# Two-expert tiles in a mixture-of-experts kernel: order of row fetch, column copy, name-table loads and slot map

**Trace summary.** The page is one execution under the profiler, slowest core; times in us unless marked ns, Lnnn a source line. Parts: engine busy times, 40 slices in busy tenths (PEclk is TensorE's granted clock), DMA queues, the critical chain, the costliest instruction groups (busy, mean ns, idle before and its releaser), DMA issues.

```text
span 424.5 us, 8740 instructions
## 1 busy us (share of the span) xinstructions
PE 375.4 (88%) x2757; PEld 346.5 (82%) x2758; DVE 273.3 (64%) x606; ACT 227.5 (54%) x501; POOL 213.9 (50%) x263
## 2 busy tenths in 40 slices
PE   8999999999999999899999494893856938999995
PEld 7878899999999989899998494683745827997995
DVE  5799889889889869889988343330322403454376
ACT  2774646465564668767885363350433404566750
POOL 5567676887877427757322364143350443452300
PEclk9999999999999999989999989796996979999999
DMA  7970000000002941089013522055351461448197
GB/s 228 298 256 1 13 26 15 22 28 12 25 15 77 355 198 31 3 270 359 20 28 123 176 84 66 25 166 171 129 167 50 149 198 34 152 126 346 56 350 240
DMA packets 40093, 54.00 MB, mean 127 GB/s; under 512 B 9594, under 2 KB 30524, under 8 KB 39292
## 3 DMA queue, kind: packets, MB, share of 16 engines
q1 hardware_dynamic: 35504, 44.08, 32.2%
q0 software_dynamic: 4480, 9.49, 6.8%
q10 hardware_dynamic: 76, 0.02, 0.0%
HBM read 39.54 MB, written 13.91 MB: 126 GB/s over the span
## 4 chain that ended last, share of the span: by engine, by line
PE 50%; DMA 14%; DVE 11%; issue 10%; POOL 6%; ACT 6%; SPq 2%; DVEq 0%; ACTq 0%; POOLq 0%
PE psum L1424 9%; PE psum L1468 9%; PE psum L1531 6%; PE psum L1671 5%; PE psum L1769 4%; PE psum L1508 4%; DMA rows_mixed<-y_rows,table_mixed 4%; POOL xsl L851 3%; DMA y_rows<-ybuf 3%; PE psum L1384 3%; DMA y_tok<-ysl,table 3%; DMA y_got<-y_tok 2%; POOL y_tok L858 2%; DMA wq_sb<-in_L_xattn_Wq 2%; PE psum L1816 2%
## 5 line engine op out<-in xcount | busy, mean ns | idle before, releaser
L858 POOL DMA_INDIRECT y_tok<-ysl,table x32 | 32.4, 1012 | 84.2 <-ACT ysl L1167 79.4
L2344 DVE TENSOR_TENSOR xsT_lo<-psum,xsT_hi 128x512 fp32r<-128x512 f32 x12 | 8.3, 692 | 64.2 <-ACT xsT_hi L1173 64.2
L851 POOL DMA_INDIRECT xsl<-y_rows,table x32 | 31.2, 974 | 36.0 <-PE psum L1531 11.8
L824 POOL DMA_INDIRECT names<-named,pos x32 | 35.9, 1122 | 16.5 <-issue 7.6
L779 POOL TENSOR_TENSOR Eb<-Eb,rinv 128x512 f32<-128x512 f32 x32 | 33.5, 1065 | 11.6 <-DVE rinv L2031 11.6
L1212 ACT ACTIVATE hr<-psum,b_cur 128x256 f32<-128x256 f32 x48 | 20.1, 470 | 27.8 <-PE psum L1769 13.5
L1769 PE MATMUL psum<-xsT_hi,w_cur 128*128 128x256 f32 x192 | 31.7, 287 | 0.0
L2398 DVE TENSOR_TENSOR hr_lo<-hr,hr_hi 128x512 fp32r<-128x512 f32 x24 | 16.6, 692 | 23.4 <-ACT hr_hi L1225 23.3
L1769 PEld LDWEIGHTS psum<-xsT_hi,w_cur 128*128 128x128 f32 x192 | 26.3, 191 | 4.8 <-issue 4.8
L1044 ACT ACTIVATE yTb<-psum 128x256 f32<-128x256 f32 x16 | 6.2, 384 | 42.5 <-PE psum L1488 42.5
L1531 PE MATMUL psum<-sw_hi,early_hT_hi 128*128 128x256 f32 x96 | 25.7, 298 | 2.9 <-DVE xs_all L2188 2.7
(11 more groups left out here) (305 smaller groups left out, 1262.0 us busy)
## 6 DMA issues: line engine op xcount, KB each, us to landing
w_raw<-in_L_ffn_w SPq DMA_DIRECT2D x2, 4096.0 KB, 16.1
w_mixed<-in_L_ffn_w SPq DMA_DIRECT2D x16, 512.0 KB, 4.8
y_got<-y_tok SPq DMA_DIRECT2D x8, 512.0 KB, 8.5
sw_raw<-in_L_ffn_sw SPq DMA_DIRECT2D x2, 1024.0 KB
y_rows<-ybuf SPq DMA_DIRECT2D x16, 128.0 KB, 1.7
sw_lo_kept<-sw_lo SPq DMA_DIRECT2D x1, 2048.0 KB, 8.6
sw_hi_kept<-sw_hi SPq DMA_DIRECT2D x1, 2048.0 KB, 21.7
sw_hi<-sw_hi_kept SPq DMA_DIRECT2D x2, 1024.0 KB, 6.6
```

The costliest lines, as they stand in the source:

```text
L824: nc.gpsimd.indirect_dma_start(names, bass.IndirectOffsetOnAxis(ap=pos[:, k, t:t + 1], axis=0), named[:, k, t, :], None).then_inc(scattere ...
L851: nc.gpsimd.indirect_dma_start(into[:, s % 2, :], None, y_rows, bass.IndirectOffsetOnAxis(ap=table[:, s, 0:1].bitcast(I32), axis=0)).then_ ...
L858: nc.gpsimd.indirect_dma_start(y_tok, bass.IndirectOffsetOnAxis(ap=table[:, s, 1:2].bitcast(I32), axis=0), ysl[:, s % 2, :], None).then_in ...
```

**Starting point.**

| | before |
|---|---|
| median of three runs | 426.9 us |
| profiled execution, its own time | 426.51 us |
| its span in the profile | 424.5 us |
| TensorE busy (share of the span) | 375.4 us (88%) |
| VectorE / ScalarE / GpSimd busy | 273.3 / 227.5 / 213.9 us |
| mean granted TensorE clock | 0.959 |

**Reference program.**

```python
B, N, D, H, E, S, HID, TOP_K = 2, 1024, 256, 16, 8, 2, 512, 2
x = x + tanh(g_xattn) * cross_attention(layernorm(x), ctx)        # 16 heads of 64, 64 context rows
y = layernorm(x)                                                  # 2048 tokens
shared = (sum over s of gelu(y @ sw1[s] + sb1[s]) @ sw2[s] + sb2[s]) / S
gates = y @ router_w + router_b
topv, topi = top_k(gates, 2); probs = softmax(topv)
expert_e(y) = gelu(y @ w1[e] + b1[e]) @ w2[e] + b2[e]
x = x + tanh(g_ffn) * (shared + sum over the two chosen experts of prob * expert(y))
```

**Change tried.** SyncE loads the names of all slots in one run, without waiting for tiles to be turned, the mixed tiles' names after the first six, and only then the mixed tiles' weights; GpSimd's gathers wait for batches of these loads (0, 1, 2, 3, 4 to 11, 12 to 31). GpSimd gathers the rows of mixed tile m after its work of double 2m-1 instead of 2m, and does not wait any more for a mixed scatter to land. The mixed output tile moves from the place of the turned columns to that of the hidden rows (`h_mixed`), so SyncE loads the next bias into `h_mixed` after the mixed scatter has landed, behind the second weights. ScalarE copies a mixed tile's columns before the pair's columns instead of after the second GELU. VectorE computes the half-slot part of the slot map in three pieces between the hidden parts of shared sub-step 2, so that the whole map is complete there and the accumulations of sub-step 1 come before it.

```diff
--- before.py
+++ after.py
@@ -67,6 +67,7 @@
 NAME_TILES = (E - 1) * NT + TOK * TOPK // P + E - 1
 NAME = 3
 IN_FLIGHT = 4
+TABLE_BATCHES = (0, 1, 2, 3, 4, 12, SLOT_TILES)
 COPIES = 3
 GAP = 32
 BLOCKS = P // GAP
@@ -146,7 +147,7 @@
         h_mixed = at_words("h_mixed", [P, HID], AT_LATE_Y)
         rows_mixed = at_words("rows_mixed", [P, D], AT_LATE_Y + HID)
         x_mixed = at_words("x_mixed", [P, KD, P], AT_LATE_Y + HID + D)
-        y_mixed = at_words("y_mixed", [P, D], AT_LATE_Y + HID + D)
+        y_mixed = at_words("y_mixed", [P, D], AT_LATE_Y)
         assert HID + 2 * D <= (NSUB - EARLY) * KD * SUB and AT_W2_HI + W_WORDS <= AT_LATE_Y
         sw1_s = [v[:, 0:SW_WORDS].rearrange("p (s k n) -> p s k n", s=S, k=KD) for v in sw_s]
         sw2_s = [v[:, SW_WORDS:].rearrange("p (m n) -> p m n", m=SHC) for v in sw_s]
@@ -325,15 +326,15 @@
         summed = sem("summed")
         NAMES_MADE = 5 + 2 * TOPK
         ROWS_CLEARED, NO_NAMES_MADE, VBD_CLEARED = NAMES_MADE + 2, NAMES_MADE + 5, NAMES_MADE + 6
-        table_loaded = [sem(f"table_loaded{i}") for i in range(IN_FLIGHT)]
+        table_loaded = [sem(f"table_loaded{i}") for i in range(len(TABLE_BATCHES) - 1)]
         got = [sem(f"got{i}") for i in range(NT // GROUP_OUT)]
         xsl_loaded = [sem(f"xsl_loaded{i}") for i in range(2)]
         xsl2_loaded = [sem(f"xsl2_loaded{i}") for i in range(2)]
         half_used, sw_moved, late_kept, y_late_back, sw1_back, sw2_back = (
             sem(n) for n in ("half_used", "sw_moved", "late_kept", "y_late_back", "sw1_back", "sw2_back"))
-        tm_loaded, rm_loaded, w1m_loaded, w2m_loaded, pe_mixed, act_mixed, hm_ready, ym_stored, y_mixed_free = (
+        tm_loaded, rm_loaded, w1m_loaded, w2m_loaded, pe_mixed, act_mixed, hm_ready, ym_stored = (
             sem(n) for n in ("tm_loaded", "rm_loaded", "w1m_loaded", "w2m_loaded", "pe_mixed", "act_mixed", "hm_ready",
-                             "ym_stored", "y_mixed_free"))
+                             "ym_stored"))
         TURNED, HIDDEN, TURNED_BACK, GIVEN = range(1, 5)
         ACT_FREE, ACT_COLUMNS, ACT_GELU, ACT_OUT = 1, 2, 3, 4
         w1_moved = sem("w1_moved")
@@ -448,6 +449,11 @@
             return 2 <= d < DOUBLES and d % 2 == 0
 
         HS_TURNS = DOUBLE0
+
+        def batch_of(s):
+
+            n = max(i for i, first in enumerate(TABLE_BATCHES[:-1]) if first <= s)
+            return n, TABLE_BATCHES[n + 1] - TABLE_BATCHES[n]
 
         def experts(eng):
 
@@ -599,10 +605,12 @@
                     sp.wait_ge(pe_mixed, (m - 1) * 4 + GIVEN)
                 chosen_experts = experts_of(m)
                 for a, e in enumerate(chosen_experts):
+                    sp.dma_start(w2_mixed[:, a, :, :], w2[at(e)].rearrange("e (m p) n -> p (e m) n", p=P)
+                                 ).then_inc(w2m_loaded, 16)
+                if m:
+                    sp.wait_ge(ym_stored, 16 * m)
+                for a, e in enumerate(chosen_experts):
                     sp.dma_start(h_mixed[halves[a], :], b1[at(e)].rearrange("e n -> (e n)").partition_broadcast(HALF)
-                                 ).then_inc(w2m_loaded, 16)
-                for a, e in enumerate(chosen_experts):
-                    sp.dma_start(w2_mixed[:, a, :, :], w2[at(e)].rearrange("e (m p) n -> p (e m) n", p=P)
                                  ).then_inc(w2m_loaded, 16)
 
             def bring_back(part, lo, done):
@@ -614,27 +622,19 @@
             sp.wait_ge(scattered, 16 * TOPK * NT)
             regs = [sp.alloc_register(f"names{n}") for n in range(IN_FLIGHT)]
             for s in range(SLOT_TILES):
-                if s == IN_FLIGHT:
+                if s == DOUBLE0:
                     for m in range(MIXED):
                         load_mixed_names(m)
-                if s == DOUBLE0:
-                    load_mixed_first(0)
-                    load_mixed_second(0)
-                for m in range(1, MIXED):
-                    if s == 4 * m + tile_of(3):
-                        load_mixed_first(m)
-                    if s == 4 * m + tile_of(4):
-                        load_mixed_second(m)
-                if s == SLOT_TILES - 2:
-                    sp.wait_ge(pe_mixed, (MIXED - 1) * 4 + GIVEN)
-                    bring_back(0, False, sw1_back)
                 n = s % IN_FLIGHT
-                if s >= IN_FLIGHT:
-                    sp.wait_ge(xt_psum, s - IN_FLIGHT + 1)
                 sp.load(regs[n], name_tile[0:1, entry(s):entry(s) + 1])
                 row = sp.snap(regs[n], min_val=0, max_val=NAME_TILES - 1)
                 sp.dma_start(table[:, s, :], name_tiles[at(row)].rearrange("a p c -> p (a c)")
-                             ).then_inc(table_loaded[n], 16)
+                             ).then_inc(table_loaded[batch_of(s)[0]], 16)
+            for m in range(MIXED):
+                load_mixed_first(m)
+                load_mixed_second(m)
+            sp.wait_ge(pe_mixed, (MIXED - 1) * 4 + GIVEN)
+            bring_back(0, False, sw1_back)
             sp.wait_ge(ym_stored, 16 * MIXED)
             sp.dma_start(yT_late, yT_kept[:, :]).then_inc(y_late_back, 16)
             sp.wait_ge(h_psum, SINGLE1)
@@ -834,7 +834,8 @@
 
             def gather(s):
 
-                pool.wait_ge(table_loaded[s % IN_FLIGHT], 16 * (s // IN_FLIGHT + 1))
+                n, tables = batch_of(s)
+                pool.wait_ge(table_loaded[n], 16 * tables)
                 if s == 0:
                     pool.wait_ge(sh_lo, (EARLY - 1) * PAIRS + 1)
                     pool.wait_ge(first_pair_used, 1)
@@ -860,7 +861,7 @@
 
             def gather_mixed(m):
 
-                pool.wait_ge(tm_loaded, 32 * (m + 1))
+                pool.wait_ge(tm_loaded, 32 * MIXED)
                 if m:
                     pool.wait_ge(pe_mixed, (m - 1) * 4 + TURNED)
                 else:
@@ -874,10 +875,7 @@
                 pool.wait_ge(act_mixed, m * 3 + ACT_OUT)
                 nc.gpsimd.indirect_dma_start(y_tok, bass.IndirectOffsetOnAxis(ap=table_mixed[:, m, 1:2].bitcast(I32), axis=0),
                                              y_mixed[:, :], None).then_inc(ym_stored, 16)
-                pool.wait_ge(ym_stored, 16 * (m + 1))
-                pool.sem_inc(y_mixed_free, 1)
-
-            pool.sem_inc(y_mixed_free, 1)
+
             for kept in y_kept:
                 pool.wait_ge(kept, 16 * NT // 2)
             gather(0)
@@ -910,8 +908,8 @@
                         gather(tile_of(d + 3) + n)
                     if d + 3 == DOUBLES:
                         gather(SINGLE1 + n)
-                if d % 2 == 0 and d // 2 < MIXED:
-                    gather_mixed(d // 2)
+                if d % 2 and (d + 1) // 2 < MIXED:
+                    gather_mixed((d + 1) // 2)
             for s in range(SINGLE1 + 1, SLOT_TILES):
                 if s + 2 < SLOT_TILES:
                     gather(s + 2)
@@ -1228,14 +1226,14 @@
                 gelus(0)
                 if u == 1:
                     mixed_gelu(j)
+                if u == 0:
+                    mixed_columns(j)
                 if d == DOUBLES - 1:
                     turned(SINGLE1, 0)
                 else:
                     turned_wide(s + 2, 1 - par)
                 kept(0)
                 gelus(1)
-                if u == 0:
-                    mixed_columns(j)
                 kept(1)
                 if d == DOUBLES - 1:
                     turned(SINGLE1 + 1, 1)
@@ -1247,7 +1245,6 @@
             def mixed_columns(m):
 
                 act.wait_ge(pe_mixed, m * 4 + TURNED)
-                act.wait_ge(y_mixed_free, m + 1)
                 nc.scalar.activation(x_mixed[:, :, :], bank[XM_BANK][:, 0:D].rearrange("p (k n) -> p k n", k=KD), ACT.Copy
                                      ).then_inc(act_mixed, 1)
 
@@ -2243,42 +2240,59 @@
             link(nc.vector.tensor_scalar(unused[:, 1, :], two_u[:, :], -1.0, float(NT), ALU.mult, ALU.add))
             link(nc.vector.tensor_scalar(unused[:, 0, :], tiles_e[:, :], -1.0, float(NT), ALU.mult, ALU.add))
             link(nc.vector.tensor_tensor(unused[:, 0, 0:E - 1], unused[:, 0, 0:E - 1], two_u[:, 1:E], ALU.add))
-            link(nc.vector.tensor_tensor(unused[:, 2, 0:E - 1], tiles_e[:, 1:E], tiles_e[:, 0:E - 1], ALU.subtract))
-            link(nc.vector.tensor_scalar(unused[:, 2, 0:E - 1], unused[:, 2, 0:E - 1], float(NT), None, ALU.add))
-            parts = ((slice(0, SINGLE_SLOTS), ends_s[:, 0:E - 1]), (PAIR_SLOTS, in_pairs[:, PADE:PADE + E - 1]),
-                     (HALF_SLOTS, odd_halves[:, 0:E - 1]))
+            whole = slice(0, PAIR_SLOTS.stop)
+            parts = ((slice(0, SINGLE_SLOTS), ends_s[:, 0:E - 1]), (PAIR_SLOTS, in_pairs[:, PADE:PADE + E - 1]))
             for part, stops in parts:
                 size = part.stop - part.start
                 link(nc.vector.tensor_tensor(passed[:, part, :], iota_slot[:, part].unsqueeze(2).broadcast_to([P, size, E - 1]),
```

(51 more changed lines are left out.)

**Effect.** The edit saved 8.1% of the run time.

The changed kernel takes 392.74 us (median of four runs, 392.24 to 393.78) against 426.97 us before; the ratio is 0.919, with a 95% interval of 0.915 to 0.923. The forecast was 401 us, range 393 to 412: the direction was right, but the gain of 34.2 us is larger than the 27.8 us of the sum, and the time lies just under the range. The profiled execution took 392.24 us, its span is 390.3 us.

What follows compares the result with a forecast made beforehand. No engine is full in the double-tile stage; TensorE's wait for two-expert rows ends last. The sum 20.4 + 4.7 + 4 + 3.5 + 2.7 - 7.5 = 27.8 us gave 399, marked to 401 us, range 393 to 412.

Steps and rivals of the forecast that it cites:

- Rows of two-expert tiles 1 to 3: Double-tile stage: fetched after the odd double, three of TensorE's four waits for these rows go, worth 20.4 us.
- the clock: Double-tile stage: the clock that TensorE's idle stretches cost comes back in part, about 4 us in all.
- The late bias: Mixed tiles: next bias load waits for the mixed store to land; charged 2.5 us for each of three tiles, 7.5 us.
- Name tables ahead of the weights: At L1634: the 5.5 us wait shrinks, counted as 3.5 us since gather 4 now waits for a batch of eight.
- Columns copied ahead of the pair's: At L1816: the earlier copy removes most of a 4.7 us wait; the sum counts 4.7 us.
- Slot map in three pieces: At L1531: with the map of halves out from ahead of the additions, the 2.7 us there go.
- The slower outcome of about 430 us: Later slot map delays second weights and name scatters eight microseconds each, bias wait takes each tile's gain; slower chance 0.03.
- mark-down from 399 to 401 us: Whole kernel: the summed forecast of 399 us was set to 401 us, as gains rarely all arrive.

**Why the prediction was right in direction and too small in size.**

The main cause of the measured gain is the earlier fetch of the two-expert tiles' rows, one double ahead of their turn: with that fetch alone put back to its old place the kernel took 413.44 us instead of 392.74 us, so 20.7 of the 34.2 us hang on it. It needs the moved output for this: made alone in the kernel before, the earlier fetch gave 11.4 us. The name tables ahead of the weights are the second cause: made alone in the kernel before, they took it from 427.98 to 418.3 us.

Point by point:

- **Rows of two-expert tiles 1 to 3, 20.4 us forecast, and the clock, about 4 us: right.** TensorE's waits for these rows fell from 26.8 us in four to 6.0 us in one, that of tile 0, whose fetch has not moved. In the two pairs of doubles between the turns of tiles 1 and 3 the granted clock rose from 0.87 to 1.00 and TensorE's busy time fell from 19.4 to 17.6 us each; behind the turn of tile 3 it fell by 1.6 us more, 5.3 us together. In the pair behind tile 0 the clock stayed at 0.87. Undoing the fetch cost 20.7 us net of the late bias of 2.4 to 3.7 us (below), for which TensorE then does not wait: 23 to 24 us together, against 24.4 us forecast.
- **The fetch needs the output's new place: not seen.** The prediction counted the new place only as a cost. With the earlier fetch alone in the kernel before, the gain was 11.4 us: TensorE then waited 12.2 us for the columns, which share a place with the output of the tile before, whose store had not landed.
- **The late bias, 7.5 us forecast (2.5 us for each of three tiles): the mechanism was right, the size was the first term that failed.** The output now lies where the next bias goes, so that bias is loaded only after the output's store has landed. VectorE did wait for it, 6.2 us in three tiles, and TensorE behind VectorE 2.4 us. With the output in a place of its own and the bias loaded early, the kernel took 390.37 us, 2.4 us less, and the stretches of the three tiles became 3.7 us shorter; so the cost is 2.4 to 3.7 us. The forecast had put VectorE's delay at 4.5 us a tile, and for tile 1 it was 2.0 us. The store landed in 2.4 us and not in the 3.6 us of the trace before, so the bias was ready about 11.5 us after the last product of the tile before instead of 13.2 us, and VectorE wanted it 9.5 us after that product instead of 8.8 us. Part of the delay was covered: TensorE turns the hidden rows only after 3.1 us of the next double's products, and it waited 0.75 us.
- **Name tables ahead of the weights, 3.5 us forecast: the second term that failed.** Alone they gave 9.7 us, and the stretch from the first single tile's turn to the first double went from 26.81 to 19.75 us in the changed kernel, 7.1 us. The forecast took 2 us off TensorE's wait of 5.5 us for single tile 5, because the fetch of tile 4 now waits for a batch of eight tables. That deduction was wrong: GpSimd waited 3.4 us for that batch, but TensorE did not wait for a single row of tiles 4 and 5. And the wait of 5.5 us had left a lower clock behind it, which was not counted: the single tile after it took 3.44 us from its turn to its first product, at a granted clock of 0.50, where 2.00 us is usual. In the kernel before, the names of tile 6 stood in SyncE's queue behind the weights of mixed tile 0, and GpSimd waited 9.5 us for them, with the rows of tile 5 next in its own queue. SyncE had waited 3.3 us for the shared experts ahead of these weights. The names were issued 4.7 us after GpSimd began to wait, behind the weights, and GpSimd went on 4.9 us after that; the three tables issued there took 4.1 us to land (median), where the two ahead of the weights took 1.6 us. "DMA engines do not wait on semaphores", says the Trainium skill (DMA: Bandwidth & Descriptors, section Anatomy of one DMA — SWDGE (gpsimd) path): the wait is held on the issuing sequencer before dispatch. By that rule all that stands behind a waiting load on that sequencer waits too, and the trace agrees, with SyncE's 3.3 us; the rest of the delay lay in the issue of the weights and in the landing behind them.
- **Columns copied ahead of the pair's, 4.7 us forecast: not a gain of its own beside the other parts.** With only this put back the kernel took 392.97 us. The wait of 4.2 us returned, and the bias wait of 2.4 us went, as the first mixed product came later. The two waits stand one behind the other on the same chain, so the sum counted a gain and a cost that partly cancel, as if they were apart.
- **Slot map in three pieces, 2.7 us forecast: wrong.** The wait at the additions went, and one of 3.8 us came a few microseconds later, at the columns of shared sub-step 3, which now stand behind the last piece of the map on VectorE. Undivided again, the kernel took 391.8 us, so the pieces gained nothing. The work had not left VectorE, and VectorE was the engine that TensorE waited for in that stretch.
- **The slower outcome of about 430 us** did not come: the second weights were loaded 5.4 us later (185.80 instead of 180.44 us), and the first single tile was turned only 1.35 us later.

The parts measured one by one do not add up to the total: 20.7 us for the fetch, 9.7 for the tables and 0.2 for the columns, less 0.9 for the map, give 29.7 us, and 34.2 us were gained. A row of kernels shows where the rest lies. The tables alone took the kernel before from 427.98 to 418.3 us, and TensorE still waited 4.1 us for the columns. With every part of the change but the earlier fetch it took 413.44 us, 4.9 us less, and this wait was gone; the earlier fetch then took it to 392.74 us. So with the rows still late, the moved output, the columns and the map gave 4.9 us together. Beside the earlier fetch the order of the columns gave 0.2 us, within the spread, since the late bias takes its place. How the 4.9 us divide was not run apart. The last 1.8 us of the miss were a mark-down from 399 to 401 us because "gains rarely all arrive", which no row supported.

**What to carry over.**

A delay on an engine that feeds the bottleneck costs less by the work that the bottleneck still has in hand; look for that work in the timeline before charging the delay. When two waits follow each other on one chain, price the chain, not the waits: removing the first can uncover the second. When loads that wait for a late event share a queue with small tables that do not, put the tables first; and when a buffer is shared by two steps, a faster start of one of them helps only if the other has moved out.

**What was not expected of the hardware.**

A stretch of waiting costs beyond itself: after the 4.51 us wait the same product took 3.68 us instead of 1.94 us, and the granted clock of a pair of doubles was 0.84 to 0.92 where TensorE waited 3.7 to 7.0 us for rows or columns (in the kernel before, with the fetch put back, and with the earlier fetch alone) and 1.00 where it waited 0.8 us at most. The indirect store of the mixed output landed in 2.4 us in the changed kernel, in 3.6 us before and in 4.3 us with the earlier fetch alone; what else was moving then differs between the three, and which transfer makes the difference was not tested.
